# Two cross-convolution layers: TensorE in four 64x64 tiles, rows in two parts, blocks of the columns made by TensorE

### What is the reference?

```python
wI = w + eye(16)
ret = einsum('BGMTS,GMN->BGNTS', x, wI)
hq = einsum('BGMTS,BTGIM->BGITS', x, qw1)             # rank 2, a pair of factors for each row t
ret = ret + einsum('BGITS,BTGIM->BGMTS', hq, qw2)
hk = einsum('BGMTS,BSGIM->BGITS', x, kw1)             # rank 2, a pair of factors for each column s
ret = ret + einsum('BGITS,BSGIM->BGMTS', hk, kw2)
ret = ret + x * qdd[t] + x * kdd[s]                   # diagonals over the channels
```

### Which lines change?

TensorE is used as four tiles of 64x64. The eight groups of partitions become two halves (i) of four groups, and the columns of a group become two sides (j), each with 64 columns. A row's product is now four matmuls with 64 contracted, 64 stationary and 64 moving columns (`QUADRANTS`), to two banks; a weight holds four groups and not eight. The rows are worked on in two parts of 64: rows0, columns0, columns1, rows1 for the first part, then for the second, with neighbouring steps interleaved. W0 and W1 keep the weights of all columns for both parts. The columns' rank-two products come from TensorE (`make_columns`), from factors that GpSimd has multiplied by masks (`lay`); VectorE adds the diagonals. The rows' blocks are made once a layer, each partition with its own rows, and TensorE copies them to the groups (`copy_rows`), so that PSUM is what the spreads of the rows read. The inputs of parameters are laid out anew.

```diff
@@ constants and shares @@
-NEAR = BANK // ROWS
-BATCH = 32
-WEIGHT_SLOTS = 3
-RIGHT_SLOTS = 8
-STEPS = ("rows0", "columns0", "columns1", "rows1")
-WARM_UP = 15
+HALF = 64
+SIDE = COLS // 2
+PARTS = 2
+PART_ROWS = ROWS // PARTS
+PART_PAIRS = PART_ROWS // PAIR
+NEAR = BANK // HALF
+FILLS = PART_ROWS // NEAR
+FILL_PAIRS = 3
+MAKE_BANK = 2 * FILL_PAIRS
+SECOND_BANK = MAKE_BANK - 2
+QUADRANTS = ((0, 0), (1, 1), (0, 1), (1, 0))
+ROW_BATCH = 32
+ROW_SLOTS = 3
+COL_BATCH = 16
+PIECES = 2
+PIECE = SIDE // PIECES
+NEAR8 = PIECE // NEAR
+WARM_UP = 10
...
+    + [("columns0", 0, 0), ("columns0", 0, 1)]
+    + [f for n in range(2, FILLS) for f in (("columns0", 0, n), ("columns1", 0, n - 2))]
...
+ACT_SPREADS = {("rows0", 0): 4, ("rows0", 1): 4, ("columns0", 0): 2, ("columns1", 0): 2, ("columns0", 1): 2,
+               ("columns1", 1): 3, ("columns0", 2): 2, ("columns1", 2): 3, ("columns0", 3): 2, ("rows1", 0): 0,
+               ("columns1", 3): 2, ("rows0", 2): 0, ("rows1", 1): 4, ("rows0", 3): 4, ("rows1", 2): 4, ("rows1", 3): 4}
+DVE_SPREADS = {("rows0", 0): 4, ("rows0", 1): 4, ("columns0", 0): 2, ("columns1", 0): 2, ("columns0", 1): 2,
+               ("columns1", 1): 1, ("columns0", 2): 2, ("columns1", 2): 1, ("columns0", 3): 2, ("rows1", 0): 4,
+               ("columns1", 3): 2, ("rows0", 2): 4, ("rows1", 1): 0, ("rows0", 3): 0, ("rows1", 2): 0, ("rows1", 3): 0}
+SHARED_ROWS = (("rows0", 0), ("rows0", 1))
...
+        X = sb("X", [P, PAIRS, 2, SIDE, PAIR])
+        Y = sb("Y", [P, 2, PART_PAIRS, SIDE, PAIR])
+        W0 = sb("W0", [P, 2, SIDE, HALF])
+        W1 = sb("W1", [P, 2, SIDE, HALF])
+        WR = sb("WR", [P, ROW_SLOTS, ROW_BATCH, HALF])
+        SL = sb("SL", [P, 2, 2 * NEAR8, HALF])
+        SR = sb("SR", [P, 2, 2 * NEAR8, P])
+        C = sb("C", [P, 2, 2, PIECE, CH])
+        F = sb("F", [P, LAYERS, RANK, PIECES, 2 * NEAR8, CH])
+        KD = sb("KD", [P, LAYERS, 2, SIDE])
...
@@ the making of the blocks (before) @@
-        def make(engine, wait_on, part, diag, chained, ready):
-            ...
-            chained(engine.tensor_tensor(base, left[RANK], delta[:, :].unsqueeze(1).broadcast_to(shape), ALU.mult))
-            ...
-            products = [engine.tensor_tensor(right[i], left[i], right[i], ALU.mult) for i in range(RANK)]
-            chained(*products)
-            chained(engine.tensor_tensor(right[0], right[0], right[1], ALU.add))
-            engine.tensor_tensor(right[0], right[0], base, ALU.add).then_inc(ready, 1)
...
@@ SyncE @@
+                sp.dma_start(RL[:, :, :, :].rearrange("q l i t -> q (l i t)"), row_left).then_inc(row_left_loaded, DMA)
+                load_row_right(0)
+                load_x(0)
+                load_x(1)
+                sp.dma_start(KD[:, :, :, :].rearrange("q l i s -> q (l i s)"), col_diag).then_inc(diag_loaded, DMA)
+                load_x(2)
+                load_x(3)
+                sp.dma_start(F[:, 1].rearrange("q f p k n -> q (f p k n)"), col_factors[1]
+                             ).then_inc(factors_loaded[1], DMA)
+                for j in range(4, 8):
+                    load_x(j)
+                load_row_right(1)
+                for j in range(8, CHUNKS):
+                    load_x(j)
+
+                for j in range(CHUNKS):
+                    wait_dve_done(sp, ("rows1", j // FILLS, j % FILLS))
+                    sp.dma_start(out[j], X[:, CHUNK2 * j:CHUNK2 * (j + 1)].rearrange("q a i s c -> q (a i s c)")
+                                 ).then_inc(stored, DMA)
+                sp.wait_ge(stored, DMA * CHUNKS)
...
@@ GpSimd: masked factors and diagonals of the columns @@
+                def lay(nth):
+
+                    step, piece = COL_MAKES[nth]
+                    layer = int(step == "columns1")
+                    pool.wait_ge(factors_loaded[layer], DMA)
+                    if nth >= 2:
+                        wait_made(pool, COL_MAKES[nth - 2])
+                    shape = [P, 2 * NEAR8, GROUPS_HALF, CH]
+                    nc.gpsimd.tensor_tensor(SL[:, nth % 2].rearrange("q k (g n) -> q k g n", n=CH),
+                                            F[:, layer, 0, piece].unsqueeze(2).broadcast_to(shape),
+                                            mask[:, :].unsqueeze(1).unsqueeze(3).broadcast_to(shape), ALU.mult
+                                            ).then_inc(factors_laid, 1)
+                    shape = [P, 2 * NEAR8, NEAR, CH]
+                    nc.gpsimd.tensor_tensor(SR[:, nth % 2].rearrange("q k (v n) -> q k v n", n=CH),
+                                            F[:, layer, 1, piece].unsqueeze(2).broadcast_to(shape),
+                                            near8[:, :].unsqueeze(1).unsqueeze(3).broadcast_to(shape), ALU.mult
+                                            ).then_inc(factors_laid, 1)
+                    pool.wait_ge(diag_loaded, DMA)
+                    if nth >= 2:
+                        before, piece_before = COL_MAKES[nth - 2]
+                        wait_spread(pool, (before, 2 * piece_before + 1))
+                    shape = [P, 2, PIECE, CH]
+                    nc.gpsimd.tensor_tensor(C[:, nth % 2],
+                                            KD[:, layer, :, PIECE * piece:PIECE * (piece + 1)].unsqueeze(3
+                                                                                                ).broadcast_to(shape),
+                                            delta[:, :].unsqueeze(1).unsqueeze(1).broadcast_to(shape), ALU.mult
+                                            ).then_inc(diag_laid, 1)
+
+                pool.wait_ge(masks_ready, 6)
+                for nth in range(len(COL_MAKES)):
+                    lay(nth)
...
@@ ScalarE @@
+                def spread(step, nth):
+
+                    batch = (step, nth)
+                    wait_blocks(act, batch)
+                    for group in range(GROUPS_HALF - ACT_SPREADS[batch], GROUPS_HALF):
+                        dst, src = (column_operands(batch, group) if step in ("columns0", "columns1") else
+                                    row_operands(batch, slice(int(batch in SHARED_ROWS), 2), group))
+                        nc.scalar.activation(dst, src, ACT.Copy, scale=mask[:, group:group + 1]
+                                             ).then_inc(act_spread, 1)
+
+                def evacuate(step, part, n):
+
+                    fill = (step, part, n)
+                    first = banks_of(fill)
+                    wait_full(act, fill)
+                    if step == "rows0":
+                        nc.scalar.activation(y_rows(n, 0), rows_of(PS[:, first]), ACT.Copy)
+                        nc.scalar.activation(y_rows(n, 1), rows_of(PS[:, first + 1]), ACT.Copy).then_inc(act_done, 1)
+                    else:
+                        nc.scalar.activation(x_columns(part, n, 0), columns_of(PS[:, first]), ACT.Copy)
+                        nc.scalar.activation(x_columns(part, n, 1), columns_of(PS[:, first + 1]), ACT.Copy
+                                             ).then_inc(act_done, 1)
...
+                for n in range(FILLS):
+                    evacuate("rows0", 0, n)
+                    if n == 1:
+                        spread("columns0", 0)
+                    if n == 3:
+                        spread("columns1", 0)
+                    if n == 5:
+                        spread("columns0", 1)
+                spread("columns1", 1)
+                for n in range(FILLS):
+                    evacuate("columns1", 0, n)
+                    if n == 0:
+                        spread("columns0", 2)
+                    if n == 1:
+                        spread("columns1", 2)
+                    if n == 3:
+                        spread("columns0", 3)
+                    if n == 4:
+                        spread("rows1", 0)
+                        spread("columns1", 3)
+                    if n == 5:
+                        spread("rows0", 2)
+                    if n == 7:
+                        spread("rows1", 1)
+                for n in range(FILLS):
+                    evacuate("rows0", 1, n)
+                    if n == 2:
+                        spread("rows0", 3)
+                    if n == 5:
+                        spread("rows1", 2)
+                spread("rows1", 3)
+                for n in range(FILLS):
+                    evacuate("columns1", 1, n)
...
@@ VectorE @@
+                def make_rows(layer):
+
+                    shape = [P, CH, CH]
+                    left = [RL[:, layer, i].unsqueeze(2).broadcast_to(shape) for i in range(FACTORS)]
+                    right = [RR[:, layer, i] for i in range(RANK)]
+                    wi = WI[:, layer].unsqueeze(1).broadcast_to(shape)
+                    diagonal = nc.vector.tensor_tensor(base[:, :, :], left[RANK],
+                                                       delta_rows[:, :].unsqueeze(1).broadcast_to(shape), ALU.mult)
+                    dve.wait_ge(row_right_loaded[layer], 2 * DMA)
```

(287 more changed lines are left out.)

348 lines of the change are left out of this document (126 added, 222 removed).

### What does the profiler show before the change?

The page is one execution under the profiler, slowest core; times in us unless marked ns, Lnnn a source line. Parts: engine busy times, 40 slices in busy tenths (PEclk is TensorE's granted clock), DMA queues, the critical chain, the costliest instruction groups (busy, mean ns, idle before and its releaser), DMA issues.

```text
span 156.0 us, 2682 instructions; the slowest of 8 cores (152.2 to 156.0 us)
## 1 busy us (share of the span) xinstructions
PE 130.8 (84%) x1054; PEld 129.4 (83%) x1054; DVE 130.8 (84%) x174; ACT 77.0 (49%) x126; POOL 84.6 (54%) x74
## 2 busy tenths in 40 slices
PE   6904996949931998945999999999999999999991
PEld 6904985939921997945999999999999999999991
DVE  2089999999999999999988778999998077777773
ACT  0049449742730358848029482667677795900000
POOL 8145994971998999999999999920000000000000
PEclk9995799995997599997799999999999999999999
DMA  2789999997555541402900000000000036777786
GB/s 60 135 308 307 312 321 335 345 251 233 202 168 206 210 170 51 129 2 88 315 0 4 0 0 0 4 0 0 0 4 0 0 137 273 296 299 294 305 328 230
DMA packets 8148, 24.66 MB, mean 158 GB/s; under 512 B 1072, under 2 KB 2096, under 8 KB 8136
## 3 DMA queue, kind: packets, MB, share of 16 engines
q1 hardware_dynamic: 8136, 24.50, 45.7%
HBM read 16.11 MB, written 8.39 MB: 157 GB/s over the span
## 4 chain that ended last, share of the span: by engine, by line
PE 52%; DVE 37%; DMA 4%; issue 4%; SPq 0%; DVEq 0%
PE PS L408 52%; DVE W L342 27%; DMA R<-in_row_right_dram 4%; DVE R L166 3%; DVE R L169 2%; DVE R L168 2%; DVE R L329 1%; DVE diag_dve L160 1%; SPq L197 0%; DVE X L374 0%; DVE Y L374 0%; DVE WI L363 0%; DVEq L140 0%
## 5 line engine op out<-in xcount | busy, mean ns | idle before, releaser
L408 PE MATMUL PS<-X,W 128*128 128x128 f32 x512 | 66.7, 294 | 20.5 <-issue 8.3
L408 PEld LDWEIGHTS PS<-X,W 128*128 128x128 f32 x512 | 65.5, 208 | 21.7 <-issue 16.4
L342 DVE TENSOR_SCALAR W<-R,mask 128x512 f32<-128x512 f32 (+1 forms) x75 | 59.3, 864 | 0.2
L408 PE MATMUL PS<-Y,W 128*128 128x128 f32 x512 | 57.8, 273 | 0.0
L408 PEld LDWEIGHTS PS<-Y,W 128*128 128x128 f32 x512 | 57.7, 188 | 0.0
L296 ACT ACTIVATE W<-R,mask 128x512 f32<-128x512 f32 (+1 forms) x61 | 36.2, 675 | 16.4 <-PE PS L408 11.4
L166 POOL TENSOR_TENSOR R<-L,R 128x512 f32<-128x512 f32 (+1 forms) x24 | 27.6, 1170 | 11.9 <-DMA R<-in_row_right_dram 5.0
L374 DVE TENSOR_TENSOR X<-PS,X 128x512 f32<-128x512 f32 x32 | 22.1, 692 | 11.3 <-PE PS L408 11.1
L290 ACT ACTIVATE Y<-PS 128x512 f32<-128x512 f32 x32 | 20.0, 637 | 21.3 <-PE PS L408 21.3
L290 ACT ACTIVATE X<-PS 128x512 f32<-128x512 f32 x32 | 19.7, 617 | 11.6 <-PE PS L408 11.6
L374 DVE TENSOR_TENSOR Y<-PS,Y 128x512 f32<-128x512 f32 x32 | 21.4, 699 | 3.5 <-PE PS L408 3.4
(11 more groups left out here) (13 smaller groups left out, 9.8 us busy)
## 6 DMA issues: line engine op xcount, KB each, us to landing
X<-in_x_dram SPq DMA_DIRECT2D x16, 512.0 KB, 16.8
out_dram<-X SPq DMA_DIRECT2D x13, 512.0 KB, 2.9
R<-in_col_right_dram SPq DMA_DIRECT2D x7, 512.0 KB
R<-in_row_right_dram SPq DMA_DIRECT2D x5, 512.0 KB
out_dram<-X SPq DMA_DIRECT2D x6, 256.0 KB, 2.4
R<-in_row_right_dram SPq DMA_DIRECT2D x2, 256.0 KB, 6.6
L<-in_col_left_dram SPq DMA_DIRECT2D x2, 192.0 KB, 15.1
L<-in_row_left_dram SPq DMA_DIRECT2D x1, 192.0 KB
```

The lines of the kernel that those rows point to most:

```text
L342: nc.vector.tensor_scalar(W[:, batch % WEIGHT_SLOTS, first:first + count, p, :], R[:, batch % RIGHT_SLOTS, 0, first:first + count], mask[: ...
L408: last = nc.tensor.matmul(dst, W[:, batch % WEIGHT_SLOTS, within + v].rearrange("q p n -> q (p n)"), src, start=True, stop=True)
```

### How fast was the old version?

| what | before |
|---|---|
| time, median of 3 | 155.87 us (155.68 to 156.65) |
| span of the profiled execution | 156.0 us |
| PE busy, instructions | 130.8 us, 1054 |
| DVE busy, instructions | 130.8 us, 174 |
| ACT busy | 77.0 us |
| POOL busy | 84.6 us |
| HBM read, written | 16.11 MB, 8.39 MB |
| granted TensorE clock, mean of the span | 0.934 |

### Did it help?

Slower: a run takes 2.1% more time than it did.

The changed kernel takes 159.94 us (median of 4 runs, 159.10 to 159.99) where the kernel before takes 156.26 us: a ratio of 1.0214, 95% interval 1.0158 to 1.0271. It is slower, by 1.6 to 2.7%. Forecast were 117 us, within 104 to 138.

What follows compares the result with a forecast made beforehand. VectorE until 72 us, then TensorE for 81 us, bounded the kernel before; their work was to shrink. Stages from start to store sum to 112 us, clock and waits add some 5: 117 us, range 104 to 138.

Steps and rivals of the forecast that it cites:

- What bounded the kernel before: Kernel before: VectorE bounds until 72 us with blocks and weight spreads, then TensorE runs without a gap for 81 us.
- The work that goes away: Values spread halve to 32,768 per partition, most block making leaves VectorE; VectorE needs 73 us, ScalarE 67 us.
- The overlap of the four tiles: TensorE's row product, eight records of 64 columns: 110 ns if tiles overlap fully, 442 ns one after another; 150 taken.
- the term for TensorE's issue: Eight records a row with an issue cost no row shows: 150 ns taken, 77 us of TensorE.
- The case of 221 ns: If issue costs 221 ns a row, TensorE's 113 us and the start give about 134 us.
- The stages of the sum: Start 15 us, first rows0 15, columns 28, rows1 and rows0 together 19, columns again 21, last rows1 11, store 3.
- The columns of the second part: Second pass of the column steps, after rows1 and rows0 together: 21 us in the sum.
- the final row step: The last rows1, ahead of the store: 11 us in the sum.
- The first part's rows0: First row step after the start, with its spreads: 15 us in the sum.
- The forecast of a way to a slower kernel: 64x64 tiles hardly overlap, a row over 300 ns, end about 175 us; chance 0.07 of slower by over 1%.

### Why was the prediction wrong?

The forecast was a faster kernel, 117 us, because the work of every engine shrinks. The measured one takes 159.94 us against 156.26.

**The main cause: TensorE's own program arrives too slowly.** The four tiles turn one matmul into four, and each float32 matmul into two weight loads and two matmul instructions, so TensorE runs some 8,600 instructions where it ran 2,100. They come in packets of 256 over a DMA queue: 33 packets in place of 8. Without other transfers the packets came every 3.65 us, of which TensorE worked 2.6 and stood 1.1; the average was 4.16 us from the first packet's start at 17.3 us to the last one's at 150.4. Three runs show it. With two rows taken together in one matmul (and with the first one's weight, so that every second weight's product is left out), half the instructions for as many streamed columns, the kernel took 123.36 us: 36.6 us less, with 17 packets. With 8.4 MB more of stores on each core, and TensorE's program left as it was, it took 171.27 us, with stops of 3.0 us in place of 1.1. And with half the columns streamed by as many instructions, a burst at the full clock took 2.20 us in place of 2.55, the stop behind it 1.46 in place of 1.10, and the period stayed at 3.66 us.

**What bounded the kernel before** was read rightly: VectorE up to 72 us, then TensorE for 81 us without a gap.

**The work that goes away** was sized well for VectorE, which was put at 73 us and measured 69.7, and 11% too high for ScalarE, put at 67 and measured 60.3.

**The overlap of the four tiles** was right too. A row's product, four matmuls that leave eight records, was put at 150 ns, between 110 for tiles that overlap fully and 442 for tiles one after another. In the changed kernel a burst of 128 records, 16 rows or columns, takes 2.6 us in the columns and 2.1 us in the rows: 163 and 131 ns for each. In the kernel with two rows to a matmul, which has no such stops, VectorE's adds of columns0 followed each other every 2.32 us, in which TensorE streams 16 columns' worth: 145 ns for each, with half the instructions. The Trainium skill, "TensorEngine Tiling (Array Packing)", section Instruction Overhead, gives some 60 cycles for each matmul; an estimate from it for eight records at 2.4 GHz is 200 ns. The traces show less, 131 to 163 ns at the full clock.

**The step that failed** is the term for TensorE's issue: "eight records with a cost of issue that no row shows", taken as 150 ns for a row and 77 us for all, and at worst 221 ns, as if the time in the array were all. With its weight loads a row has 16 instructions, a sixteenth of a packet: 228 ns by the supply of a quiet stretch, and 260 ns by the average period, where the array needs 131 to 163. Over 512 rows and columns the average gives 133 us where 77 were put. The row that could have shown it was in the profile before: 8 packets on the queue of instructions for a TensorE of 2,108 records of both kinds. Four times the instructions make some 33, a packet in about 4 us of a span of 130, and what such a packet takes was to be asked. The case of 221 ns fell short too: 134 us was its total, which has 21 us beside TensorE's 113, where the sum had 15 for the start and 3 for the store; by these it is 131. The Trainium skill, "Runtime: NRT & Kernel Launch", section Instruction fetch mechanics, says that an engine's program is streamed in blocks of 16 KiB, 256 instructions, and that the cost of crossing a block's end is mostly hidden. The traces agree on the block. The cost was hidden in the kernel before, when TensorE used a packet in some 14 us (four instructions in 221 ns), and is not where it uses one in 2.6 us.

**The stages of the sum** were then all too short in which TensorE was to feed two engines. The columns of the second part, put at 21 us, took 29, from 111 us until ScalarE had evacuated the last of them at 140, and the final row step, put at 11 us as VectorE's adds, took 15 us with VectorE waiting for TensorE. In the kernel with two rows to a matmul those final adds ran back to back in 9.8 us. That kernel's 123.36 us, near the forecast of 117, is the nearest that the runs come to the sum without the limit of the supply; it also spares half the weight loads. The first part's rows0 suffered most, beside the loads of x: stops of 3.0 and 3.5 us, with the first packets 7.8 and 7.1 us apart. The clock followed: 0.74 on average from 20 to 40 us, where TensorE stood much of the time.

**The forecast of a way to a slower kernel** named the wrong mechanism. It had tiles that hardly overlap, over 300 ns for a row and 175 us in all. They overlapped well, and the kernel was slower all the same.

**What stays open:** why a packet takes so long. In the quiet stretch its first record lies 1.1 us behind the start of a burst, its transfer takes 1.0 to 1.2 us, and TensorE goes on 1.3 to 1.5 us behind its end. What fills the first and the last of these wasn't tried, and that the start of a burst is what calls for the next packet is read from their regular distance and not shown. Nor was a kernel tried in which weight loads alone are added at the full clock, so their part is excluded only by the run with more stores and by the bursts.

### What carries over to other kernels?

Count the instructions of the busiest engine beside its work. Where TensorE would use 256 instructions, weight loads included, in less than 3.65 us (up to 6 beside transfers), the supply of its program bounded it here. A smaller tile needs more instructions for the same columns, so ask how many columns each instruction can stream: here the step from 64 to 128 columns, which left out half of the products, was worth 36.6 us. And transfers that no engine waits for are not free in such a stretch, since they put off the packets of the program.

### What was not expected of the hardware?

- Stores that nobody waited for, 8.4 MB on each core in 22 us, made a kernel slower by 11.3 us, through packets 4.8 to 6.0 us apart in place of 3.65.
- TensorE's packets came one to a burst: the first record 1.1 us behind the burst's start in a quiet stretch, and the next burst 1.3 to 1.5 us behind the transfer's end, beside dense stores too (1.3 to 1.4).
- On four 64x64 tiles at the full clock 128 matmul records, each with a weight load, ran in 2.1 us, some 16 ns for each.
- A wait of its own on TensorE, on a semaphore long satisfied, cost 93 to 100 ns, six to seven times an instruction's share of a packet, at a granted clock of 0.52 and 0.56.
- With half the columns streamed by each matmul and the weight loads as they were, the granted clock fell to the lower level for most of the span (mean 0.59 against 0.89), and the kernel became slower, 167.09 against 159.94 us, although TensorE had less to do.
